# A cross-attention and feed-forward kernel: loads in longer rows, context parts turned by the transposing queue, and a new order of work on the engines

**Trace summary.** How to read it: one execution, slowest core, us unless ns; L and a number is a source line. 1 busy time by engine, 2 the same in 40 slices (tenths; PEclk the granted TensorE clock), 3 DMA queues, 4 the chain that set the end, 5 groups by cost and what they waited for, 6 DMA issues and landing times.

```text
span 79.8 us, 1810 instructions; the slowest of 8 cores (76.8 to 79.8 us)
## 1 busy us (share of the span) xinstructions
PE 62.5 (78%) x522; PEld 50.9 (64%) x522; DVE 48.9 (61%) x118; ACT 31.1 (39%) x64; POOL 34.5 (43%) x44
## 2 busy tenths in 40 slices
PE   2995799998099945993999999699998599907550
PEld 2661686987078834973988989596977466704330
DVE  0053382989799899836847898389210072784850
ACT  0420339089660790392480687704120018004010
POOL 5003066059499089095094296962189000220000
PEclk9999957999985799998888888888888888888885
DMA  0788993089899944976999958999997000000000
GB/s 0 208 183 245 295 312 124 0 278 219 353 203 98 230 82 85 180 130 123 190 29 176 186 97 156 195 185 10 206 155 148 13 8 0 0 0 0 0 0 14
DMA packets 23981, 10.21 MB, mean 128 GB/s; under 512 B 22396, under 2 KB 22820, under 8 KB 23972
## 3 DMA queue, kind: packets, MB, share of 16 engines
q1 hardware_dynamic: 23396, 8.79, 60.3%
q10 hardware_dynamic: 576, 1.31, 5.6%
HBM read 4.56 MB, written 0.03 MB: 58 GB/s over the span
## 4 chain that ended last, share of the span: by engine, by line
DVE 33%; PE 22%; issue 17%; DMA 8%; SPq 8%; ACT 7%; DVEq 1%; POOL 1%; ACTq 0%; POOLq 0%
DVE part_neg L606 14%; SPq L314 8%; DMA xin<-in_x 4%; ACT probs L454 4%; DMA pT<-halves 4%; DVE halves L639 3%; DVE ctx_lo L600 3%; PE scores L876 3%; PE scores L952 2%; PE attn L852 2%; PE attn L919 2%; PE scores L835 2%; PE scores L878 2%; PE scores L877 2%; PE attn L921 1%
## 5 line engine op out<-in xcount | busy, mean ns | idle before, releaser
L376 POOL TENSOR_TENSOR halves<-probs,halves 128x512 f16<-128x512 f32 x14 | 19.5, 1390 | 12.3 <-DVE halves L639 11.3
L454 ACT ACTIVATE probs<-scores,neg_max 128x1501 f32<-128x1501 f32 (+2 forms) x9 | 11.1, 1236 | 9.7 <-DVE neg_max L617 9.0
L606 DVE TENSOR_REDUCE part_neg<-scores 128x1 f32<-128x512 f32 (+2 forms) x13 | 12.8, 994 | 3.1 <-PE scores L881 1.5
L919 PE MATMUL attn<-pT,ctx_hi 128*128 128x128 f16 x60 | 11.7, 234 | 2.6 <-DVE attnT L667 1.4
L921 PE MATMUL attn<-pT,ctx_lo 128*128 128x128 f16 x60 | 11.8, 235 | 0.0
L920 PE MATMUL attn<-pT,ctx_hi 128*128 128x128 f16 x60 | 11.8, 235 | 0.0
L876 PE MATMUL scores<-ctxT_hi,qk_hi 128*128 128x512 f32 (+1 forms) x21 | 9.8, 465 | 2.5 <-DVE qk_lo L584 2.5
L835 PE MATMUL attn<-ones 128*128 128x256 bf16 x60 | 10.4, 344 | 1.5 <-DVE ones L684 1.5
L835 PEld LDWEIGHTS attn<-ones 128*128 128x128 bf16 x60 | 7.0, 122 | 4.0 <-issue 2.0
L878 PE MATMUL scores<-ctxT_hi,qk_lo 128*128 128x512 f32 (+1 forms) x21 | 8.8, 418 | 0.0
L877 PE MATMUL scores<-ctxT_lo,qk_hi 128*128 128x512 f32 (+1 forms) x21 | 8.7, 415 | 0.0
(11 more groups left out here) (140 smaller groups left out, 122.5 us busy)
## 6 DMA issues: line engine op xcount, KB each, us to landing
wqk<-in_wqk ACTq DMA_DIRECT2D x2, 384.0 KB, 6.5
ctx<-in_ctx SPq DMA_DIRECT2D x1, 768.0 KB, 11.1
ffn<-in_ffn SPq DMA_DIRECT2D x1, 768.0 KB, 7.5
wv<-in_wv SPq DMA_DIRECT2D x1, 512.0 KB, 5.1
wo<-in_wo SPq DMA_DIRECT2D x1, 512.0 KB, 8.7
pT<-halves SPq DMA_TRANSPOSE x21, 3.3
ctxT<-in_ctxT ACTq DMA_DIRECT2D x1, 256.0 KB, 6.5
ctxT<-in_ctxT SPq DMA_DIRECT2D x1, 256.0 KB, 7.5
```

The costliest lines, as they stand in the source:

```text
L376: pool.tensor_tensor(halves[:, i, b, 1, :], probs[:, t % PROBS, b * BANK:(b + 1) * BANK], halves[:, i, b, 0, :], ALU.subtract).then_inc(lo ...
L454: nc.scalar.activation(probs[:, t % PROBS, b0 * BANK:c1], score_span(t, (b0, b1)), ACT.Exp, bias=neg_max[:, t:t + 1], accum_out=part_sum[: ...
L606: dve.tensor_reduce(part_neg[:, t, n:n + 1], score_span(t, (b0, b1)), AX.X, ALU.max, negate=True).then_inc(maxima_found, 1)
L919: nc.tensor.matmul(dst, ctx_hi[:, c, :], pT[:, b, 0, i, rows], start=(c == 0), stop=False)
```

**Old kernel.**

| | before |
|---|---|
| times, us | 82.69, 82.80, 84.84 (median 82.8) |
| profiled execution: its own time / span of its slowest core, us | 81.31 / 79.8 |
| busy, us: PE, DVE, ACT, POOL | 62.5, 48.9, 31.1, 34.5 |
| DMA queue q1 (loads and transposes) / q10 | 8.79 MB, 60.3% / 1.31 MB, 5.6% |
| GB/s in six slices of 2 us from 2 us on | 208, 183, 245, 295, 312, 124 |
| read from HBM | 4.56 MB |

**Reference program.**

```python
x = stable_layernorm(x, g_in)
q = x @ Wq
k, v = jnp.split(context @ Wkv, 2, axis=-1)
# heads of 64; one null key and null value in front
q = q * SCALE
sim = jnp.einsum('bhid,bhjd->bhij', q, k)
attn = jax.nn.softmax(sim, axis=-1)
out = jnp.einsum('bhij,bhjd->bhid', attn, v)
out = out.reshape(b, n, HEADS * DIM_HEAD) @ Wo
return stable_layernorm(out, g_out)
# kernel: x = x + xattn(layernorm(x), ctx, ...); x = x + ffn(layernorm(x), ...)
```

**Patch.**

- Loads: `ident_gin` and the first four pairs of `wqk` become one array `head` with rows of 5,120 bytes on ScalarE's queue; `ctxT` comes in two pieces (1,024 and 512 columns, padded) in place of three; the `ctx` load is gone. All loads are issued ahead of the first transpose.
- Context parts: the scale is now one for each feature, from ScalarE's squares and two small GpSimd operations (a matmul with `ones` made one for all). The parts are made in the layout of `ctxT`, high on ScalarE in one operation, low on GpSimd (two banks) and VectorE (one), and turned by three DMA transposes of the same size as those of the probabilities, two ahead of tile 0's and one behind its first.
- Queries come in two pieces (four pairs each) and their products with the key weights in four. The later queries stand behind tile 1's scores.
- VectorE casts the high parts of tile t ahead of the maximum of tile t+1 from tile 3 on. Of the low parts GpSimd has banks 0 and 2 (tile 0: only 2) and VectorE bank 1 (tile 0: 0 and 1). Tile 0's exponential is taken bank by bank.
- The sums of the rows are spread one tile at a time, and TensorE's order of `context_sum`, `values_of` and `spread_sums` is new.

```diff
-PIECES = ((0, 3), (3, 6), (6, PAIRS))
+PIECES = ((0, 4), (4, PAIRS))
+KEY_PIECES = ((0, 2), (2, 4), (4, 5), (5, PAIRS))
+PIECE_OF_KEY = (0, 0, 1, 1)
...
 WHOLE = ((0, BANKS),)
 MAX_SPANS = (BY_BANK,) * 3 + (WHOLE,) * (TILES - 3)
-EXP_SPANS = (WHOLE,) * (TILES - 1) + (BY_BANK,)
+EXP_SPANS = (BY_BANK,) + (WHOLE,) * (TILES - 2) + (BY_BANK,)
+SUMMED = [t for t in range(TILES) if EXP_SPANS[t] == BY_BANK]
+
+POOL_BANKS = ((2,),) + ((0, 2),) * (TILES - 1)
+VECTOR_BANKS = ((0, 1),) + ((1,),) * (TILES - 1)
 
...
+VECTOR_LOW = slice(2 * BANK, M)
+POOL_LOW = (slice(0, BANK), slice(BANK, 2 * BANK))
+
+LOADS = (slice(0, 2 * BANK), slice(2 * BANK, BANKS * BANK))
+LOAD_OF_BANK = (0, 0, 1)
+CTX_MOVES = 3
+MOVE = 2 * CHUNKS // CTX_MOVES
+
...
 
+            def context_moved(n):
+
+                sp.wait_ge(ctx_hi_ready, 1)
+                sp.wait_ge(ctx_pads_cleared, 1)
+                if n > 0:
+                    sp.wait_ge(ctx_low_pool_ready, n)
+                if n > 1:
+                    sp.wait_ge(ctx_lo_ready, 1)
+                part = slice(n * MOVE, (n + 1) * MOVE)
+                cols = slice(n * MOVE * P, (n + 1) * MOVE * P)
+                sp.dma_start_transpose(ctx_parts[:].rearrange("p h c d -> p (h c) d")[:, part],
+                                       ctx_halves[:].rearrange("p h n -> p (h n)")[:, cols]
+                                       ).then_inc(ctx_landed[n], 16)
+
             sp.dma_start(xin[0:N, :], a["x"]).then_inc(x_loaded, 16)
-            sp.dma_start(ident_gin[:], a["ident_gin"]).then_inc(ident_loaded, 16)
-            for k in (0, 2):
-                sp.dma_start(ctxT[:, keys_of(k)], a[f"ctxT_{k}"]).then_inc(ctxT_loaded[k], 16)
-            sp.dma_start(ctx[:], a["ctx"]).then_inc(ctx_loaded, 16)
+            for n, cols in enumerate(LOADS):
+                sp.dma_start(ctxT[:, cols], a[f"ctxT_{n}"]).then_inc(ctxT_loaded[n], 16)
+            sp.dma_start(rest_wqk[:], a["rest_wqk"]).then_inc(rest_wqk_loaded, 16)
+            sp.dma_start(wv[:], a["wv"]).then_inc(wv_loaded, 16)
+            sp.dma_start(wo[:], a["wo"]).then_inc(wo_loaded, 16)
+            sp.dma_start(ffn[:], a["ffn"]).then_inc(ffn_loaded, 16)
             sp.dma_start(null_value[:], a["null_value"]).then_inc(null_value_loaded, 16)
             sp.dma_start(gout[0:N, :], a["gout"]).then_inc(gout_loaded, 16)
-
-            sp.wait_ge(ctx_loaded, 16)
-            sp.dma_start(wv[:], a["wv"]).then_inc(wv_loaded, 16)
-            sp.dma_start(ffn[:], a["ffn"]).then_inc(ffn_loaded, 16)
-            sp.dma_start(wo[:], a["wo"]).then_inc(wo_loaded, 16)
-
+            context_moved(0)
+            context_moved(1)
             for t in range(TILES):
                 for b in range(BANKS):
                     transposed(t, b)
+                    if t == 0 and b == 0:
+                        context_moved(2)
...
             def context_root():
+                pool.wait_ge(squares_summed, 2)
+                pool.tensor_tensor(ctx_total[:], ctx_sum[:, 0:1], ctx_sum[:, 1:2], ALU.add).then_inc(squares_added, 1)
+                pool.wait_ge(squares_added, 1)
+                pool.tensor_scalar(ctx_square[:], ctx_total[:], CTX_TOP ** -2, CTX_LEAST, ALU.mult, ALU.max
+                                   ).then_inc(ctx_square_ready, 1)
                 pool.wait_ge(ctx_square_ready, 1)
                 pool.tensor_tensor(ctx_scale[:], ctx_square[:], minus_half[:], ALU.pow).then_inc(ctx_scale_ready, 1)
...
-            def scale_context(k):
-                part = slice(k * CB, (k + 1) * CB)
-                pool.wait_ge(ctx_loaded, 16)
+            def low_context(n):
+                cols = POOL_LOW[n]
                 pool.wait_ge(ctx_scale_ready, 1)
-                pool.tensor_tensor(ctx_scaled[:, part].rearrange("p c d -> p (c d)"),
-                                   ctx[:, part].rearrange("p c d -> p (c d)"),
-                                   ctx_scale[:].to_broadcast([P, BANK]), ALU.mult).then_inc(ctx_scaled_ready, 1)
+                pool.tensor_tensor(ctx_scaled[:, cols], ctxT[:, cols],
+                                   ctx_scale[:].to_broadcast([P, cols.stop - cols.start]), ALU.mult
+                                   ).then_inc(ctx_scaled_ready, 1)
+                pool.wait_ge(ctx_hi_ready, 1)
+                pool.wait_ge(ctx_scaled_ready, n + 1)
+                pool.tensor_tensor(ctx_halves[:, 1, cols], ctx_scaled[:, cols], ctx_halves[:, 0, cols], ALU.subtract
+                                   ).then_inc(ctx_low_pool_ready, 1)
...
@@ -397,15 +439,13 @@
             root()
             pool.memset(probs[:, :, COLS:], 0.0).then_inc(pads_cleared, 1)
             low_ctxT(1)
-            low_ctxT(2)
+            pool.memset(ctx_halves[:, :, M:], 0.0).then_inc(ctx_pads_cleared, 1)
             context_root()
-            scale_context(0)
-            scale_context(1)
+            for n in range(2):
+                low_context(n)
             for t in range(TILES):
-                for b in range(BANKS - 1):
+                for b in POOL_BANKS[t]:
                     low_part(t, b)
-                if t == 0:
-                    scale_context(2)
                 null_probability(t)
...
+            def high_context():
+                act.wait_ge(ctx_scale_ready, 1)
+                nc.scalar.activation(ctx_halves[:, 0, 0:M], ctxT[:, 0:M], ACT.Copy, scale=ctx_scale[:]
+                                     ).then_inc(ctx_hi_ready, 1)
+
+            def sum_squares(n):
+                cols = LOADS[n]
+                act.wait_ge(ctxT_loaded[n], 16)
+                nc.scalar.activation(squares[:, cols], ctxT[:, cols], ACT.Square, accum_out=ctx_sum[:, n:n + 1]
+                                     ).then_inc(squares_summed, 1)
...
-            def copy_spread(g):
-                cols = group_cols(g)
-                width = cols.stop - cols.start
-                act.wait_ge(inv_spread, g + 1)
-                if g > 0:
-                    act.wait_ge(attn_drained, GROUPS[g][0])
-                nc.scalar.copy(null_row[0:1, cols], side[0:1, 256:256 + width]).then_inc(null_row_ready, 1)
-                nc.scalar.copy(spread[:, 0:width], side[:, 0:width]).then_inc(spread_copied, 1)
+            def copy_spread(t):
+                act.wait_ge(inv_spread, t + 1)
+                if t >= 2:
+                    act.wait_ge(attn_drained, t - 1)
+                nc.scalar.copy(spread[:, t % 2, :], side[:, 0:P]).then_inc(spread_copied, 1)
+                nc.scalar.copy(null_row[0:1, rows_of(t)], side[0:1, P:2 * P]).then_inc(null_row_ready, 1)
...
-
-            load_weights(0)
-            act.dma_start(ctxT[:, keys_of(1)], a["ctxT_1"]).then_inc(ctxT_loaded[1], 16)
-            load_weights(1)
-            load_weights(2)
+            act.dma_start(head[:], a["head"]).then_inc(head_loaded, 16)
             act.wait_ge(constants_set, 2)
             nc.scalar.activation(scrap[:], minus_half[:], ACT.Exp)
 
             copy_queries(0)
-            high_ctxT(0)
+            sum_squares(0)
             high_queries(0)
+            high_queries(1)
             high_ctxT(2)
-            sum_squares()
-            copy_queries(1)
+            sum_squares(1)
+            high_context()
             exp(0, 0)
             first_high_part(0)
-            high_context(0)
-            high_queries(1)
-            copy_queries(2)
+            exp(0, 1)
+            copy_queries(1)
+            exp(0, 2)
             exp(1, 0)
             first_high_part(1)
-            high_context(1)
-            high_queries(2)
+            high_queries(3)
             repeat_inverses(0)
-            high_context(2)
             for t in range(2, TILES - 1):
                 exp(t, 0)
                 first_high_part(t)
                 repeat_inverses(t - 1)
-                if t == 3:
-                    copy_spread(0)
-                if t == 5:
-                    copy_spread(1)
+                copy_spread(t - 2)
             exp(TILES - 1, 0)
             first_high_part(TILES - 1)
             exp(TILES - 1, 1)
...
+            def high_queries(n):
+                rows = piece_rows(n)
+                dve.wait_ge(qk_filled, n + 1)
+                dve.tensor_copy(qk_hi[:, rows], qk_bank[n][:, 0:rows.stop - rows.start]).then_inc(qk_hi_ready[n], 1)
+
...
+            def low_context():
+                cols = VECTOR_LOW
+                dve.wait_ge(ctx_hi_ready, 1)
+                dve.scalar_tensor_tensor(ctx_halves[:, 1, cols], ctxT[:, cols], ctx_scale[:], ctx_halves[:, 0, cols],
+                                         ALU.mult, ALU.subtract).then_inc(ctx_lo_ready, 1)
 
             def maximum(t, n):
...
 
-            def last_low_part(t):
-                i, b = t % HALVES, BANKS - 1
...
+            def low_part(t, b):
+                i = t % HALVES
+                if b == 0:
+                    dve.wait_ge(first_hi_ready, t + 1)
+                else:
+                    dve.wait_ge(hi_ready, t + 1)
```

(149 more changed lines are left out.)

147 lines of the change are left out of this document (61 added, 86 removed).

**Forecast.** The prediction took the one queue that turns the probabilities as the limit. From 82.8 us it took 1.4 (queue ends earlier), 0.8 (values of heads) and 0.2 (projection), giving 80.4 us, range 78.6 to 83.2.

**Outcome.** Faster: a run takes 3.5% less time than it did.

| | before | after |
|---|---|---|
| time, median of 21 runs each, us | 82.69 | 81.3 |
| lowest of them, us | 80.58 | 78.13 |
| ratio of times | | 0.9651 (95%: 0.9546 to 0.9756) |
| profiled execution: its time / span of its slowest core, us | 81.31 / 79.8 | 79.14 / 77.6 |
| spans of its eight cores, us | 76.8 to 79.8 | 71.8 to 77.6 |

The kernel became 3.5% faster (2.4 to 4.5%); 0.9651 x 82.8 is 79.9 us, and 80.4 had been forecast. The ratio compares the undisturbed runs of both kernels alone, which for the changed kernel are only two (78.13 and 78.61 us); the medians of all runs give 0.983. The time is that of the slowest core, and in the two profiles the cores now lie much further apart: the fastest gained 5.0 us, the slowest 2.2.

A forecast was written before the change was run, and what follows sets the result against it.

The forecast's parts named there:

- The gain at the end of that queue: Queue turning the probabilities: its last landing comes at 61.2 us instead of 62.56, -1.4 us.
- the two reasons that it gave for a shorter stretch: Transposing queue: late 1.8 MB and 0.77 MB context loads leave the stretch; high parts are cast ahead of the maximum.
- VectorE's order: VectorE: tile 4's high parts, cast at 44.46 us behind tile 5's maximum, caused one gap in the queue; no separate size.
- The price of a transpose: Transposing queue: 36 us left for 21 transposes, 1.7 us each.
- some 4 us of idle time: Transposing queue before the change: its 41.9 us stretch is nearly full, with idle gaps of only some 4 us.
- The start and the end of the stretch: Transposing queue: context parts leave near 17.5 and 20 us; 23 transposes x 1.7 + 1.5 us latency end near 60.6.
- such a late start, at 23 us: Context parts awaiting GpSimd's low parts delay tile 0's transposes: queue ends near 64 us, time 83.5; slower by over 2%: 0.12.
- The loads in front: Transposing queue: the change takes the late 1.8 MB of loads and the 0.77 MB context load out of the stretch.
- The head load: Kernel start: the 640 KB head delays the first queries by about 1 us, inside the estimate of 17.5 us.
- The context in the queue: Transposing queue: three added transposes of the same size cost 3 x 1.7 = +5.1 us.
- The end: Behind the last landing: values of heads leave the chain, -0.8 us, and a little of the projection, -0.2 us.
- The values of tiles 4 and 5: Behind the last landing: values of heads of these tiles leave the chain, 0.39 + 0.43 us, taken as -0.8 us.

**Why the prediction came out right.**

The forecast was 80.4 us, with a range of 78.6 to 83.2. It holds, and it had the right limit and the right direction: the transposing queue ends earlier. The number is luck in part. The gain at the end of that queue was three times what it forecast, TensorE's clock, which it left out, took most of the rest back on the slowest core, and neither of the two reasons that it gave for a shorter stretch was found to matter for the queue.

**The main cause.** The queue that turns the probabilities no longer idles. Mean idle time between its issues fell from 6.2 to 0.8 us a core, so its last transpose landed at 57.5 instead of 61.7 us, although a context part stood in the stretch as well. It had idled because halves came only every 5.5 us a tile; now they come every 4.8, and three issues cost 4.2. The forecast had only 1.4 us here. Of the 4 us that the fastest core gained (76.7 to 72.6 us, medians of the runs on one chip), the slowest kept 1.4 (79.8 to 78.4).

**What fills the queue is not one step of the change.** The forecast gave VectorE's order as one cause of the gaps: high parts cast behind the next tile's maximum. With that order undone alone the queue still idled only 0.5 us; with the old choice of banks alone, 1.5; with the loads of wv, wo and ffn issued later, 0.4; with tile 0's spread sums copied a tile later, 1.5. In the kernel before, the new order alone left 5.6 us of idle time and the new banks alone 6.2: there the halves kept their pace (16.6 and 16.4 us for three tiles, 16.4 before), and only the engine that the queue waited for changed. Copying the spread sums a tile later gave back about half of the faster pace, 15.3 us for three tiles in place of 14.3 to 14.5. What makes up the rest, and which set of steps is enough, stays open; no two were tried together.

**A full queue is not enough.** With VectorE's order undone the last transpose landed at 56.4 us, 1.1 us earlier than in the changed kernel, and yet the median was 82.04 us beside 80.95 for the kernel before (ratio 0.9993, 0.9919 to 1.0067): the whole gain was gone. It went behind the queue, with TensorE's clock: the two cores of its profile without half clock between 48 and 63 us took 73.7 and 74.0 us, the four with 10.2 us of it 76.7 to 78.3.

**The price of a transpose, put at 1.7 us, was too high, and the idle time too low.** The price came from dividing the queue's share of DMA time by 21. Back to back in the changed kernel they leave every 1.40 us (1.25 of issue, 0.15 between), and over the whole stretch of the profiled core every 1.54 (21 steps in 32.25 us, the context part among them). With the price so high, the forecast saw some 4 us of idle time on the profiled core of the kernel before, which had 8.1 (6.2 on the mean), and so little to gain.

**The start and the end of the stretch.** The forecast let a context part leave at 20 us and tile 0's first transpose one price later, at 21.7, and put the last landing 3.2 us (1.7 and 1.5) behind its issue. On the mean of the cores that transpose left at 21.4 us, and the last landing came 3.5 us behind its issue, so both were near. On the slowest core, which sets the time, the first two context parts did leave at 17.0 and 18.6 us, but tile 0's first transpose waited 3.2 us for VectorE's low part, which stands behind two tiles' maxima, and left at 23.2. The forecast had named such a late start, at 23 us, as the way to 83.5 us, by its price of 1.7. Forecast: 20 + 23 x 1.7 + 1.5 = 60.6 and some gaps, 61.2. Measured on that core: 23.2 + 32.3 + 3.5 = 59.0. A start 1.5 us late was paid for by steps 0.16 us shorter, 3.4 us over 21 of them, and by gaps that these steps already hold. The gain at the last landing was so 3.6 us between the two slowest cores where 1.4 had been forecast.

**The loads in front, counted as part of the gain, were worth nothing that can be seen.** With the loads of wv, wo and ffn issued some 3 us earlier than in the kernel before, in place of some 11 us earlier, the last transpose landed at 57.1 us and the median was 79.11 us beside 80.95 for the kernel before. In the kernel before only the last 0.8 to 2.9 us of them lay in the stretch of the transposes. The head load was to delay the first queries by 1 us; on the mean of the cores they began at 8.3 us before and 7.8 after.

**The context in the queue costs about what one issue costs.** With two of its three transposes left out, and the sums reading the first part again, the last landing came 0.9 to 1.0 us earlier, and the ratio to the kernel before was 0.9426 (0.9335 to 0.9517). The forecast took three at 1.7 us each, 5.1 us of queue; only the one behind tile 0's first stands in the stretch.

**The end was right.** Behind the sums of the last tile 1.0 us was to go; 0.9 went (16.0 to 15.1 us on the mean of the cores). The values of tiles 4 and 5 (0.82 us of the forecast) now stand ahead of those sums.

**The missing term is TensorE's clock.** Between 48 and 63 us, none of the eight cores of the kernel before was at half clock, and three of the changed kernel's were (six of eight in a second profile). In the profiles of both kernels and of every variant of them, 88 cores in all, TensorE ended its sums 1.0 to 2.0 us behind the last landing where there was no half clock in that stretch (41 cores), and 4.5 to 6.8 us behind where there were 8 us or more of it (16 cores). On one chip, cores whose mean clock was 0.93 or more had a median span of 77.6 us for the kernel before and 73.2 for the changed one: 4.4 us gained. On cores under 0.87 it was 79.3 and 76.2 (9 and 5 spans), and 79.3 in 29 such spans of the changed kernel's first 22 runs: at most 3 us gained. The time is that of the slowest of eight. In the profile, the slowest core had half clock from 50.7 to 57.6 us. Its stretch from 50 to 63 us, in the window table (length, then busy time of TensorE first, granted clock third from the end):

```profile
50.00:63.00 13.00, 12.25 (x138) 10.33 (x138) 3.11 (x11) 4.61 (x18) 6.79 (x9) 0.74 0.68 116
```

Its chain of waits shows the price, one matmul of the context sums at half clock (0.11 us) and one at full clock (0.06 us):

```profile
55.96 0.11 PE attn L955
...
60.48 0.06 PE scores L953
```

TensorE ended its sums 3.5 us behind the last landing, where the slowest core of the kernel before needed 1.1. What differs ahead of the falls is how the idle time lies. Between 45 and 62 us TensorE's gaps over 0.3 us came to 2.0 us a core in the kernel before, and to 2.1 and 2.5 in two profiles of the changed one; but the longest gap of a core was 0.6 to 1.3 us before and 1.2 to 2.6 after. A long gap did not bring a fall each time: a core with one of 2.17 us had none before 63.9 us. The Trainium skill, in the page "TensorE: Matmul & The Clock Gate", section "What's actually happening", says that the clock gate is set by how busy the array has been recently. The trace agrees as far as it goes: on the slowest core of another run TensorE was busy for 1.23 of the 4 us ahead of the fall to 1.2 GHz, and with matmuls of zeros in these waits the half-clock time went from 4.1 to 0.7 us a core (2.1 in the first profile), the mean clock of all runs from 0.910 to 0.941 and the median from 80.0 to 78.68 us (4 runs each).

**What to carry to other kernels.**

Price a queue that takes its work in order by the spacing of its issues when nothing holds it (here 1.40 us) and by its own table of waits, and not by its share of DMA time: here the table already had 8.8 us of waits for GpSimd's halves, which is the size of what there was to gain. The engine that such a table names is not yet the cause: the new banks alone turned 8.8 us of waiting for GpSimd into 2.0, and 6.2 for VectorE, with as much idle time as before. Compare the pace at which work arrives (5.5 us a tile) with what the queue needs (4.2), and look for what sets that pace. And where the time is that of the slowest of several cores, a shorter wait chain that leaves TensorE idle in bursts can lose in the clock what it gained in the queue; read the spread of the cores, compare the mean of the cores of two profiles and not one core of each, and try to fill such waits. A second queue is no easy way around the limit: the Trainium skill, page "DMA: Bandwidth & Descriptors", section "Silent corruption: two transposing streams in flight at once", says that transposes issued from two queues must not be in flight together, which no run here tested.

**What the runs showed of the hardware.**

- A transpose of 128 x 1024 fp16 takes its queue 1.22 to 1.26 us to issue, and 0.15 us pass before the next; with up to three in flight they mostly land 3.1 to 3.5 us after their issue begins. Now and then an issue takes 1.8 to 3.3 us, and a landing 4.5 to 6.1.
- The granted clock had a third value. On two cores of the kernel before it stood at 0.81, between the full 2.4 GHz and the half, without a break from 35.8 to 71.9 us and from 35.6 to 78.0 us.
- Falls to half clock came at different times on cores that ran the same program, and between 48 and 63 us they began anywhere from 49.1 to 54.1 us in one profile of the changed kernel. They lasted between 3.4 and 13.7 us over all kernels. With one of 10.2 us, two cores of that profile took 77.6 and 79.7 us instead of 72.9 to 75.9.
